# A recommender tower: another order of loads and gathers in the prologue, and low-part passes last in each split unit

### What is the reference?

```python
e = jnp.stack([tbl_0[ids[:, 0]], ..., tbl_38[ids[:, 38]]], axis=1)      # (2048, 39, 16)
x0 = xk = e
for idx, (W, b) in enumerate([(w0, b0), (w1, b1), (w2, b2)]):           # W: (39, fields of xk, 128)
    z = jax.nn.relu(jnp.einsum('bhd,bkd,hks->bsd', x0, xk, W) + b[None, :, None])
    if idx != 2:
        xk = z[:, :64, :]
        direct.append(z[:, 64:, :])
    else:
        direct.append(z)
z = jnp.sum(jnp.concatenate(direct, axis=1), axis=-1)
h = jnp.concatenate([z, dense_ctx], axis=1)
h = jnp.maximum(h @ W_top1 + b_top1, 0.0)
h = jnp.maximum(h @ W_top2 + b_top2, 0.0)
y = h @ W_top3
```

### Which lines change?

In the prologue the index load of block 1 goes ahead of the save of block 0's rows, the `x3` load of tile 1 and the refill of its first unit go ahead of the late loads of tile 0, and the other refills come in the order 1, 3, 2. Of block 1's 39 gathers, 31 instead of 14 stand ahead of `layer0(0, 1)`, then 4 instead of 12 and 4 instead of 13 inside and behind `layer0(0, 2)`. TensorE takes a split unit's passes in another order: for all chunks of the unit the two passes that read `p_hi`, behind a wait for `p_hi`, then those that read `p_lo`, behind a wait for `p_lo`; before, one wait for `p_lo` stood ahead of all three. The passes are the same in number and shape. In layer 0 this order holds chunk by chunk.

```diff
+            load_ids(1)
             save_rows(0)
-            load_ids(1)
             sp.wait_ge(xT_saved, XT_SAVES * 16)
             load_x3(0, 0)
             for k in (0, 3, 1, 2):
                 load_unit0(0, 0, k)
             load_early(0, 0)
+            load_x3(0, 1)
+            refill_units0(0, 0, 0, (0,))
             load_late(0, 0)
-            load_x3(0, 1)
-            refill_units0(0, 0, 0, (0, 3, 1, 2))
+            refill_units0(0, 0, 0, (1, 3, 2))
...
-            BLOCK1 = (14, 26)
+            BLOCK1 = (31, 35)
...
-            def split_chunk(out, w_hi, w_lo, hi, lo, start, stop):
+            def high_passes(out, w_hi, w_lo, hi, start):
 
                 nc.tensor.matmul(out, w_hi, hi, start=start, stop=False)
-                nc.tensor.matmul(out, w_hi, lo, start=False, stop=False)
-                return nc.tensor.matmul(out, w_lo, hi, start=False, stop=stop)
+                nc.tensor.matmul(out, w_lo, hi, start=False, stop=False)
+
+            def low_pass(out, w_hi, lo, stop):
+
+                return nc.tensor.matmul(out, w_hi, lo, start=False, stop=stop)
...
                     if u.split:
+                        pe.wait_ge(hi_ready, u.number + 1)
+                        for j in range(u.chunks):
+                            ch = u.chunk + j
+                            high_passes(z[:, :], w_hi[n][:, ch, :], w_lo[n][:, ch, :], p_hi[:, u.buf, j, :],
+                                        begin and j == 0)
                         pe.wait_ge(lo_ready, u.number + 1 + S_RING)
+                        for j in range(u.chunks):
+                            last = low_pass(z[:, :], w_hi[n][:, u.chunk + j, :], p_lo[:, u.buf, j, :],
+                                            end and j == u.chunks - 1)
...
                 if split:
-                    last = split_chunk(z, w_hi[0][0:R0, ch, :], w_lo[0][0:R0, ch, :], p0_hi[0:R0, buf0(t, k), j, :],
-                                       p0_lo[0:R0, buf0(t, k), j, :], start, stop)
+                    if j == 0:
+                        pe.wait_ge(hi0_ready, S0 * g + k + 1)
+                    high_passes(z, w_hi[0][0:R0, ch, :], w_lo[0][0:R0, ch, :], p0_hi[0:R0, buf0(t, k), j, :], start)
+                    if j == 0:
+                        pe.wait_ge(lo0_ready, S0 * g + k + 1)
+                    last = low_pass(z, w_hi[0][0:R0, ch, :], p0_lo[0:R0, buf0(t, k), j, :], stop)
```

More of the change, by code:

```diff
@@ L844, in contract @@
                 for m, u in enumerate(units):
+                    n = u.layer
+                    begin, end = begins and m == 0, ends and m == len(units) - 1
                     if u.split:
+                        pe.wait_ge(hi_ready, u.number + 1)
[3 more added lines that the diff above has]
+                                        begin and j == 0)
                         pe.wait_ge(lo_ready, u.number + 1 + S_RING)
+                        for j in range(u.chunks):
+                            last = low_pass(z[:, :], w_hi[n][:, u.chunk + j, :], p_lo[:, u.buf, j, :],
+                                            end and j == u.chunks - 1)
                     else:
                         pe.wait_ge(plain_ready, u.number + 1)
[L849 to L859, removed]
+                        for j in range(u.chunks):
+                            last = nc.tensor.matmul(z[:, :], w[n][:, u.chunk + j - SPLIT_CHUNKS[n], :],
+                                                    prod[:, u.buf, j, :], start=begin and j == 0,
+                                                    stop=end and j == u.chunks - 1)
                     last.then_inc(split_used if u.split else plain_used, 1)
@@ L868, in contract0 @@
                 split, c, n = UNITS0[k]
[L869 to L875, removed]
+                z, ch = z0[t % 2][:, :], c + j
                 start, stop = k == 0 and j == 0, k == N0 - 1 and j == n - 1
                 if split:
-                    last = split_chunk(z, w_hi[0][0:R0, ch, :], w_lo[0][0:R0, ch, :], p0_hi[0:R0, buf0(t, k), j, :],
-                                       p0_lo[0:R0, buf0(t, k), j, :], start, stop)
+                    if j == 0:
[4 more added lines that the diff above has]
+                    last = low_pass(z, w_hi[0][0:R0, ch, :], p0_lo[0:R0, buf0(t, k), j, :], stop)
                 else:
+                    pe.wait_ge(prod0_ready, g + 1)
                     last = nc.tensor.matmul(z, w[0][0:R0, ch - SPLIT_CHUNKS[0], :], prod0[0:R0, j, :],
```

### What does the profiler show before the change?

How to read it: one execution, slowest core, us unless ns; L and a number is a source line. 1 busy time by engine, 2 the same in 40 slices (tenths; PEclk the granted TensorE clock), 3 DMA queues, 4 the chain that set the end, 5 groups by cost and what they waited for, 6 DMA issues and landing times.

```text
span 2602.0 us, 27653 instructions
## 1 busy us (share of the span) xinstructions
PE 2462.4 (95%) x7872; PEld 1478.6 (57%) x7872; DVE 2210.3 (85%) x1873; ACT 1099.5 (42%) x1284; POOL 1747.1 (67%) x1262
## 2 busy tenths in 40 slices
PE   0568899999999999999999999999999999999999
PEld 0335466666666666666666666666666665666643
DVE  1467799999999999999999989999999999999950
ACT  0233344444444444444444444444444444444422
POOL 5467678677867778676767867676767877645210
PEclk9889899999999999999999999999999999999999
DMA  7847477778866687877766887777667887667310
GB/s 207 240 132 220 133 234 207 213 191 223 229 206 199 199 239 193 211 207 236 202 212 201 208 228 201 214 203 242 202 189 212 214 218 214 215 206 219 122 49 0
DMA packets 302381, 513.26 MB, mean 197 GB/s; under 512 B 31481, under 2 KB 67182, under 8 KB 302348
## 3 DMA queue, kind: packets, MB, share of 16 engines
q1 hardware_dynamic: 281420, 505.77, 66.4%
q0 software_dynamic: 20928, 7.12, 2.8%
HBM read 489.05 MB, written 32.06 MB: 200 GB/s over the span
## 4 chain that ended last, share of the span: by engine, by line
PE 79%; POOL 10%; issue 4%; DMA 2%; DVE 2%; SPq 1%; ACT 1%; ACTq 0%; POOLq 0%; DVEq 0%
PE z L858 39%; PE z L825 12%; PE z L827 11%; PE z L826 11%; POOL emb L448 6%; POOL sprod L481 2%; PE z L881 2%; POOL p_lo L488 2%; DMA xroll<-x_transposed 1%; DVE p_lo L741 1%; PE z L955 1%; ACT p_hi L606 1%; SPq L313 1%; PE tp L819 1%; PE z L943 0%
## 5 line engine op out<-in xcount | busy, mean ns | idle before, releaser
L858 PE MATMUL z<-prod,w 128*128 128x512 f32 x2816 | 1307.6, 594 | 0.0
L606 ACT ACTIVATE p_hi<-sprod 128x1024 fp32r<-128x1024 f32 x576 | 588.3, 1021 | 865.7 <-DVE sprod L734 857.6
L825 PE MATMUL z<-p_hi,w_hi 128*128 128x512 f32 (+1 forms) x1536 | 854.8, 556 | 79.1 <-DVE p_lo L741 41.4
L734 DVE TENSOR_TENSOR prod<-z,xbc 128x1024 f32<-128x1024 f32 x704 | 849.8, 1215 | 0.0
L741 DVE TENSOR_TENSOR p_lo<-sprod,p_hi 128x1024 fp32r<-128x1024 f32 x576 | 705.6, 1225 | 140.7 <-ACT p_hi L606 136.4
L858 PEld LDWEIGHTS z<-prod,w 128*128 128x128 f32 x2816 | 535.2, 190 | 451.2 <-issue 401.1
L734 DVE TENSOR_TENSOR sprod<-z,xbc 128x1024 f32<-128x1024 f32 x576 | 709.9, 1233 | 90.3 <-ACT z L573 59.7
L488 POOL TENSOR_TENSOR p_lo<-sprod,p_hi 120x1024 fp32r<-120x1024 f32 x189 | 450.0, 2381 | 440.1 <-ACT p_hi L589 439.3
L448 POOL DMA_INDIRECT emb<-tbl,idx x624 | 594.9, 953 | 204.5 <-issue 174.8
L827 PE MATMUL z<-p_hi,w_lo 128*128 128x512 f32 (+1 forms) x1536 | 610.4, 397 | 0.0
L826 PE MATMUL z<-p_lo,w_hi 128*128 128x512 f32 (+1 forms) x1536 | 609.0, 396 | 0.0
(11 more groups left out here) (52 smaller groups left out, 326.9 us busy)
## 6 DMA issues: line engine op xcount, KB each, us to landing
xbc<-x_transposed SPq DMA_DIRECT2D x192, 768.0 KB, 10.8
xroll<-x_transposed SPq DMA_DIRECT2D x192, 512.0 KB, 10.8
xbc<-x_transposed SPq DMA_DIRECT2D x192, 512.0 KB, 10.4
xbc<-x_transposed SPq DMA_DIRECT2D x64, 1024.0 KB, 8.1
x_transposed<-xT SPq DMA_DIRECT2D x64, 312.0 KB
xroll<-x_transposed SPq DMA_DIRECT2D x64, 256.0 KB, 12.9
xbc<-x_transposed SPq DMA_DIRECT2D x64, 256.0 KB, 11.8
x<-x_transposed SPq DMA_DIRECT2D x192, 80.0 KB
```

The source lines that it names most:

```text
L606: nc.scalar.activation(p_hi[:, u.buf, :, :], sprod[:, :, :], ACT.Copy).then_inc(hi_ready, 1)
L734: nc.vector.tensor_tensor(out[:, 0:n, :], xk[:, :].unsqueeze(1).to_broadcast([P, n, COLS]), xbc[:, b, c:c + n, :], ALU.mult).then_inc(read ...
L825: nc.tensor.matmul(out, w_hi, hi, start=start, stop=False)
L858: last = nc.tensor.matmul(z[:, :], w[n][:, ch - SPLIT_CHUNKS[n], :], prod[:, u.buf, j, :], start=start, stop=stop)
```

### How fast was the old version?

| What | Value |
|---|---|
| Median of 3 runs (lowest, highest) | 2602.71 us (2600.61, 2603.34) |
| Profiled execution: its time, its span | 2603.77 us, 2602.0 us |
| TensorE busy (mean granted clock) | 2462.4 us, 95% (0.989) |
| VectorE, GpSimd, ScalarE busy | 2210.3 us, 1747.1 us, 1099.5 us |
| TensorE busy in 300 to 460 us, 2300 to 2460 us | 158.79 of 160 us, 160.00 of 160 us |
| TensorE busy in 220 to 260 us, 260 to 300 us | 33.10 of 40 us, 30.54 of 40 us |
| DMA engines busy in 60 to 160 us, by stretches of 20 us | 0.81, 0.90, 0.86, 0.80, 0.80 |
| Share of gathers (L448) in the chain of waits of the first 260 us | 25.6% |

### Faster or slower?

The kernel now needs 1.1% less time.

The kernel after takes 2572.66 us (median of 4 runs, 2571.27 to 2573.62) against 2601.81 us before (median of 4, 2600.61 to 2603.34): 29.15 us less, a ratio of 0.9887 with a 95% interval from 0.987 to 0.9904. The forecast was 2581 us, with a range from 2563 to 2594 us. In the profiled executions the span falls from 2602.0 to 2571.4 us, by 30.6 us.

The account below looks back on a forecast made before the run. TensorE, busy without gaps from about 300 us, can gain only in prologue and first block: 17.6 us idle, about 3 us clock, a few before, less 4 us, about 20 us; passes 1 to 3 us. Forecast 2581 us, range 2563 to 2594 us.

Parts of the forecast that it names:

- main cause: GpSimd, prologue: 17 gathers of 1.25 us, 21 us, move into 21.8 us idle; tile 3 reached about 21 us earlier.
- The prologue's sum: Prologue and first block: regained idle time, slow clock and a few us before, less 4 us, make about 20 us.
- the idle 17.6 us: TensorE, three 20 us stretches of block 1: idle 5.0 + 9.0 + 3.6 us can be taken back.
- about 3 us of slow clock: TensorE, same three stretches: about 3 us regained from a lower granted clock, 0.92 and 0.82.
- a few us from before: TensorE, ahead of the three stretches: a few us more can be taken back.
- 4 us for the loads as the next limit: DMA engines, busy by 0.8 to 0.9 until 160 us: loads can become the next limit, 4 us taken off.
- The loads: Prologue: earlier index load starts gathers some 8 us sooner; earlier first refill brings tile 1's product forward by perhaps 5 us.
- the passes: TensorE: the new order of passes shortens only waits of the prologue, by 1 to 3 us in all.
- TensorE waits for nothing: After the prologue: TensorE has no waits left to shorten; a satisfied wait is free, next pass after 0.23 us.
- The strongest way to a slower kernel: TensorE, 768 split units: extra wait delays the following weight load 0.05 us each, 38 us more, 2621 us; slower: chance 0.04.

### Why was the prediction right in its direction and main cause, and where terms were mis-sized?

**The main cause of the measured outcome is the place of block 1's row gathers on GpSimd.** With only this split changed (31, 4 and 4 gathers instead of 14, 12 and 13) the kernel took 2582.84 us, 20.3 us less than the kernel before, where the whole change brings 29.15 us. The prediction had it as 17 gathers of 1.25 us, 21 us, that move from a chain which TensorE waits on into 21.8 us in which GpSimd stood idle for a load. That is what the traces show: the idle time falls to 1.28 us, the layer-0 product of tile 3 starts 21.85 us sooner, and TensorE, which worked 42.45 of 60 us between 140 and 200 us, works all 60, at the full granted clock. What the prediction did not name is the link between the two: ScalarE waited 12.92 us to round GpSimd's late layer-0 product, the rounding of a layer 1 or 2 product stood behind it, and TensorE waited 11.05 us for what follows from that one.

**The prologue's sum came near partly by luck.** The prediction added the idle 17.6 us between 140 and 200 us, about 3 us of slow clock in them and a few us from before, took off 4 us for the loads as the next limit, and had about 20 us. With gathers and loads changed and the old order of passes the kernel is 22.8 us faster. The 17.6 us came whole. The few us from before did not: ahead of 140 us TensorE waited 40.8 us for split products before, and 42.6 us in that kernel. The deduction was not needed, though loads did hold up the products of tiles 1 and 2 in the kernel after (by up to 4.41 us of waiting). These two terms nearly cancelled. What makes up the rest of the 22.8 us, beyond the 17.6 us and the clock, was not divided.

**The gain from the clock was about 1.3 us, not 3.** The granted clock averaged 0.92 and 0.82 between 160 and 200 us, where TensorE had stood idle for 2.75 and 11.05 us at a time; it is 1.00 there now. Such averages mix the two levels, 1.2 and 2.4 GHz, and they count idle time too, in which the lower level costs nothing: the passes of one unit from 161.85 to 162.77 us follow one another after 0.23 us, as at the full clock. In the rows at the lower level a rounded pass follows the one before it after 0.43 us (184.16, 184.59 us). Six passes and twelve fp32 matmuls took from 183.57 us (the row of the 11.05 us wait) to the first of these rows before, 7.84 us, and from the second to the third after, 6.55 us, so the slow clock cost about 1.3 us there:

```profile
191.41 0.80 PE L825 MATMUL z<-p_hi,w_hi 120*128 120x512 f32 x1
...
163.30 0.80 PE L826 MATMUL z<-p_hi,w_hi 128*128 128x512 f32 x1
...
169.85 0.80 PE L826 MATMUL z<-p_hi,w_hi 120*128 120x512 f32 x1
```

**The loads behaved as described, and are worth little.** The prediction hoped for the gathers to start some 8 us sooner (57.48 instead of 65.25 us: 7.8 us) and for tile 1's first product perhaps 5 us sooner; it starts 7 us sooner. But the next product waits for its own refill until 110.81 us (113.05 before) and that of tile 2 for its load until 128.24 us (129.03 before). With the order of loads alone changed, the kernel took 2601.20 us against 2603.11 us, a ratio whose interval reaches to 1.0001; added to the new places of the gathers, it brought 2.5 us (2582.84 to 2580.34 us). The gathers need neither the earlier index load nor the earlier refill to fit: without them the last gather starts at 105.15 us, ahead of a product that waits for its load until 110.59 us.

**The term that was mis-sized most is that of the passes.** The prediction gave them 1 to 3 us, all in the prologue, because later "TensorE waits for nothing". With the order of passes alone changed the kernel took 2595.41 us, 7.7 us less than before. 2.9 us of lead are there by block 2 (transposes at 323.76 instead of 326.62 us), as large as was forecast. The rest comes later, in a part that was taken to be full: once in each block TensorE waited for `p_lo` of one unit, and a block took 147.25 us; with the passes on `p_hi` first it takes 146.77 us. Twelve blocks, from 3 to 15, make 5.85 us. In the block that was followed through both traces 0.49 of its 0.51 us arise at this one wait. At the end TensorE waits 1.3 us longer for the dense inputs (3.5 instead of 2.2 us).

The rows for this stood in the profile of before: 2.3 us of idle time in twelve waits between 460 and 2300 us. The prediction looked at TensorE's busy share, which rounds them away, and at one step between two passes (1000.52 to 1000.75 us), whose wait was already satisfied. Even the waits show less than half of the 5.85 us, because a matmul's record ends later than the time at which the next could start: a group of fp32 matmuls is recorded until 503.87 us in the kernel after, and the next pass starts at 503.30 us. The Trainium skill, "Trainium Kernel Development and Optimization", section "Performance Expectations", calls matmul busy time a bad metric for how close a kernel is to its limit (roofline), because matmuls are pipelined. The trace agrees, with 1837.70 of 1840 us busy in a stretch that held over 5 us to gain.

Why the order of the passes matters at all: in one such wait of the kernel before ScalarE had `p_hi` ready at 528.03 us, `p_lo` came at 529.29 us, and TensorE stood in front of passes that needed only `p_hi`, since the wait stood ahead of the whole unit. The Trainium skill, "TensorE: Matmul & The Clock Gate", section "Step-by-step: what each phase is for", says that matmuls stay in program order and that only weight loads are pulled ahead. The trace agrees: no pass on the ready `p_hi` ran until the wait ended.

**The strongest way to a slower kernel did not come about.** It held that the extra wait inside each of 768 split units costs 0.05 us. A low pass behind that wait starts 0.23 us after the pass before it (497.49, 497.72 us), as other passes of its kind do; and a block became 0.49 us shorter, not longer. In this the prediction was right: a wait that is already satisfied cost nothing that could be measured.

In sum: the gathers 20.3 us, the loads 1.9 us alone or 2.5 us on top of the gathers (both together 22.8 us), the passes 7.7 us, together 30.5 us from the separate runs, and 29.15 us measured for the whole.

### What carries over to other kernels?

When an engine that works in program order stands idle for a load early and is late later, move work that is not needed yet (here the next block's gathers, 1.25 us each) from the late place into the idle one. Here it was worth about the number moved times its price (17 gathers, 21 us, measured 20.3 us), as they fitted the gap and stood on the chain of waits. Before calling an engine full, compare the period of one loop in two orders, or list its waits over the whole loop: a wait of 0.2 us in each of a dozen blocks doesn't show in a busy share of 99.9%. Put a wait right in front of the first operation that needs its data, and let the operations that need less go ahead of it.

### What was not expected?

A wait that the view of waits lists with 0.23 us of idle time cost TensorE 0.50 us: the modelled end of the pipelined fp32 group ahead of it hides the other half. And the wait of a few tenths in every block has the same origin as the 11.05 us in the prologue: ScalarE stands in front of a late layer-0 rounding while the rounding that TensorE needs next is behind it (3.37 us on ScalarE in the block that was looked at, 12.92 us in the prologue). Whether another order of ScalarE's roundings would remove the wait was not run.
